# Layer norms by bn_stats with half of the apply on ScalarE, and GpSimd's input split moved one step later, in a four-layer tower on one core

## The chip, the cores and the metric

The kernel runs on one core of a Trainium2 chip. The metric is the device time of one launch in microseconds. The kernel before takes 2118.71 us (median of 3 runs, 2117.16 to 2119.12).

## The reference

The input is 8 sequences of 256 token ids, so 2048 tokens of 128 features. The reference embeds them and runs four layers, each with an attention-like and a feed-forward-like part, and adds each part to the stream `h`. Ahead of every part `h` goes through a layer norm without gain and bias; several parts have a layer norm with gain and bias of their own. The two pieces that the change touches are these:

```python
def _layernorm(x, axis=-1, eps=1e-05):
    m = jnp.mean(x, axis=axis, keepdims=True)
    v = jnp.var(x, axis=axis, keepdims=True)
    return (x - m) / jnp.sqrt(v + eps)
...
def step(h, inp):                      # the GRU of layer 2: 256 steps, hidden size 256, 8 sequences
    xz_t, xr_t, xc_t = inp
    z = jax.nn.sigmoid(xz_t + h @ Wwz.T + bwz)
    r = jax.nn.sigmoid(xr_t + h @ Wwr.T + bwr)
    c = jnp.tanh(xc_t + h * r @ Ww.T + bw)
    h_new = z * h + (1.0 - z) * c
    return (h_new, h_new)
```

## The kernel before

The program is a row of blocks. Each block gives every engine its own list of instructions, with semaphores between them, and ends in a barrier of all engines, so whatever ends last in a block sets when the next one starts. Engines take their own instructions in the order written; nothing reorders them.

**Layer norm (`normalise`, L276).** The 2048 tokens lie as 16 tiles of 128 tokens by 128 features, in 4 groups of 4 tiles. There are 13 norms: eight of the stream (ln0a, ln0f, ln1a, ln1f, ln2a, ln2r, ln3a, ln3f) without gain and bias, and five with them (ln0g, ln1b, ln1g, ln3b, ln3c). VectorE sums each group (L303) and makes the negated mean (L305), for all four groups first. ScalarE squares the centred tiles one by one with an accumulator that sums them (L339). GpSimd scales the sum and adds epsilon (L326), then raises it to the power -0.5 (L328). VectorE, in a second loop over the groups, waits for that and applies (x - mean) * rstd tile by tile (L309); with gain and bias it multiplies and adds over the whole group (L313, L315), and with `onto` it adds the group to `h` (L319). TensorE then transposes the group (L360), and ScalarE copies the transposed group out of PSUM (L345). In ln1b and ln3c the group first comes back from PSUM through ScalarE (L335); in ln1g VectorE first adds two gathered halves to it (L1708).

**The GRU loop (`gru_scan`, L2140).** A loop of 64 turns holds four steps each. In one step TensorE adds products for r, z and c in PSUM (L2200), and ScalarE takes r (L2228), z (L2230, L2231) and the candidate c (L2233). VectorE makes r*h (L2261), splits it in three parts of 16 bits (L2251, L2253), makes z*h (L2264), and a scan gives the new state (L2268), which it splits again (L2251, L2253). GpSimd copies the new state away (L2292), then copies the inputs of three steps ahead into a slot of four (L2279, `now[0]`) and splits them in two subtractions (L2283, `now[1]` and `now[2]`), the second waiting for the first:

```python
for u in range(STEPS):
    n = it * STEPS + u
    pool.wait_ge(h_full, n + 2)
    g.tensor_copy(states[:, :, :, bass.ds(n, 1)]..., h[:, (u + 1) % RH, :, 2]).then_inc(copied, 1)
    copy_inputs(n + AHEAD, (u + AHEAD) % STEPS)
```

TensorE adds the split inputs of the next step to PSUM at the end of a step (`seed`, L2188). The loop's period is the distance of two scans (L2268).

Of the kernel before, what the change touches and what calls it, by code (L numbers as in the profile page):

```python
# [15 lines left out]
P = 128  # L16
D = 128
B, S = 8, 256
N = B * S
NT = N // P  # L20
EPS = 1e-5
# [5 lines left out]
ALU = mybir.AluOpType  # L27
# [248 lines left out]
def normalise(nc, t, name, src, dst, gain=None, bias=None, transposed=None, srcT=None, onto=None, gathered=None):  # L276
# [4 lines left out]
    EACH = NT // GROUPS  # L281
    with ExitStack() as ctx:
        sb = lambda n, s, d=F32: ctx.enter_context(nc.sbuf_tensor(f"{name}_{n}", s, d))
        square, total, negmean, power, rstd = (sb("square", [P, NT, D]), sb("total", [P, NT]), sb("negmean", [P, NT]),
                                               sb("power", [P, NT]), sb("rstd", [P, NT]))
        summed, mean_ready, squared, var_ready, rstd_ready, scaled, gained, normed, turned, turned_back, src_ready, copied = (
            t.sem(f"{name}_{n}") for n in
            ("summed", "mean_ready", "squared", "var_ready", "rstd_ready", "scaled", "gained", "normed", "turned", "turned_back",
             "src_ready", "copied"))
# [6 lines left out]
        def _(dve):  # L296
            v = nc.vector
            for g in range(GROUPS):
# [4 lines left out]
                v.tensor_reduce(group(total, g), group(src, g), X, ALU.add).then_inc(summed, 1)  # L303
                dve.wait_ge(summed, g + 1)
                v.tensor_scalar(group(negmean, g), group(total, g), -1.0 / D, None, ALU.mult).then_inc(mean_ready, 1)  # L305
            for g in range(GROUPS):
                dve.wait_ge(rstd_ready, g + 1)
                for j in range(EACH * g, EACH * g + EACH):
                    last = v.tensor_scalar(dst[:, j], src[:, j], negmean[:, j:j + 1], rstd[:, j:j + 1], ALU.add, ALU.mult)  # L309
                if gain is not None:  # L310
                    last.then_inc(scaled, 1)
                    dve.wait_ge(scaled, g + 1)
# [3 lines left out]
                last.then_inc(normed, 1)  # L316
# [3 lines left out]
            dve.wait_ge(normed, GROUPS)  # L320

        @block.gpsimd
        def _(pool):
            for g in range(GROUPS):
                pool.wait_ge(squared, g + 1)
                nc.gpsimd.tensor_scalar(group(power, g), group(power, g), 1.0 / D, EPS, ALU.mult, ALU.add).then_inc(var_ready, 1)  # L326
                pool.wait_ge(var_ready, g + 1)
                nc.gpsimd.tensor_tensor(group(rstd, g), group(power, g), t.neghalf[:, 0:EACH], ALU.pow).then_inc(rstd_ready, 1)  # L328

        @block.scalar  # L330
        def _(act):
# [4 lines left out]
            for g in range(GROUPS):  # L336
                act.wait_ge(mean_ready, g + 1)
# [1710 lines left out]
STEPS = 4  # L2048
# [577 lines left out]
```

## Time and profile before

| what | value |
|---|---|
| median of 3 runs | 2118.71 us |
| profiled execution, its own time | 2123.34 us |
| profiled execution, span from first to last instruction | 2121.6 us |
| TensorE busy | 1376.7 us (65%) |
| VectorE busy | 1167.4 us (55%) |
| GpSimd busy | 756.2 us (36%) |
| ScalarE busy | 659.8 us (31%) |

PE is TensorE's matmul row, PEld its weight loads, DVE VectorE, ACT ScalarE, POOL GpSimd. A row of the timeline gives the start in us from the span's start, the length in us, the engine, the line of the kernel, the operation, what it writes and reads, how often it stands there in a row, and in brackets how long the engine was idle before and for whom it waited. A row that stands for several instructions gives the start of the first and the length from there to the end of the last.

### The profile page before, as it was taken

How to read it: one execution, taken by the hardware profiler on the slowest of the kernel's cores; microseconds unless marked ns; L12 is line 12 of the kernel's file. 1: busy time of each engine (PE TensorE's matmuls, PEld its weight loads, DVE VectorE, ACT ScalarE, POOL GpSimd, SP SyncE). 2: the span in 40 equal slices, each digit the busy share in tenths (PEclk: the TensorE clock that was granted, in tenths of full speed). 3: DMA queues.
4: the chain of work that ended last, by engine and by line, in shares of the span. 5: the costliest groups of instructions: out<-in, count | busy, mean ns of one | idle time of the engine just before them, and what ended most of it. 6: DMA issues, size and time to landing. Idle time of an engine off the chain costs nothing. (4 is left out here: it accounts for less than half of the span.)

```text
span 2121.6 us, 61904 instructions
## 1 busy us (share of the span) xinstructions
PE 1376.7 (65%) x22870; PEld 1111.6 (52%) x22870; DVE 1167.4 (55%) x3646; ACT 659.8 (31%) x2564; POOL 756.2 (36%) x1544
## 2 busy tenths in 40 slices
PE   0899412357333731299947986888888888888452
PEld 0566302312322421199944663777777777777331
DVE  1455674169316657277765774555555555555663
ACT  1555401134112330044434653222222222222331
POOL 4333304346231020545533553333333333333210
PEclk9999756779665855599977897555555555555565
DMA  6800004400540003189920000000000000000001
GB/s 109 323 2 1 1 12 117 129 1 0 192 125 1 0 8 150 53 260 319 333 73 1 1 2 1 1 0 0 0 0 0 0 0 0 0 0 0 0 0 40
DMA packets 116462, 119.57 MB, mean 56 GB/s; under 512 B 31245, under 2 KB 93266, under 8 KB 116322
## 3 DMA queue, kind: packets, MB, share of 16 engines
q1 hardware_dynamic: 88610, 98.64, 14.7%
q10 hardware_dynamic: 21120, 10.49, 1.6%
q0 software_dynamic: 6656, 9.55, 1.5%
q8 instruction: 34, 0.56, 0.1%
q14 instruction: 42, 0.34, 0.1%
HBM read 87.93 MB, written 34.87 MB: 58 GB/s over the span
## 5 line engine op out<-in xcount | busy, mean ns | idle before, releaser
L2292 POOL COPY r_states<-gs_h 128x16 f32 x256 | 54.3, 212 | 362.7 <-DVE gs_h L2268 362.7
L2283 POOL TENSOR_TENSOR gs_now<-gs_now 128x48 f32<-128x48 f32 x518 | 139.8, 270 | 41.2
L2200 PE MATMUL gs_r<-gs_h,r_wh 128*128 128x8 bf16 x2048 | 98.3, 174 | 84.2 <-DVE gs_h L2268 84.2
L2261 DVE TENSOR_TENSOR gs_rh<-gs_r,gs_h 128x16 f32<-128x16 f32 x256 | 63.1, 246 | 150.6 <-ACT gs_r L2228 150.6
L2268 DVE TENSOR_TENSOR_SCAN gs_h<-gs_weigh,gs_feed 128x48 f32<-128x48 f32 x256 | 65.9, 257 | 126.7 <-ACT gs_feed L2233 126.7
L2228 ACT ACTIVATE gs_r<-gs_r 128x16 f32<-128x16 f32 x256 | 46.8, 183 | 277.1 <-PE gs_r L2200 277.1
L2200 PEld LDWEIGHTS gs_r<-gs_h,r_wh 128*128 128x128 f16 x2048 | 75.4, 105 | 107.4 <-DVE gs_h L2268 107.4
L1518 POOL DMA_INDIRECT expert_rows<-e_yb,e_xb x96 | 95.7, 997 | 94.4 <-DVE e_yb L1653 91.8
L2200 PE MATMUL gs_c<-gs_rleft,r_wh 128*128 128x8 bf16 x3072 | 118.0, 168 | 0.0
L2200 PE MATMUL gs_r<-gs_hleft,r_wh 128*128 128x8 bf16 x3072 | 118.0, 168 | 0.0
L2200 PE MATMUL gs_z<-gs_hleft,r_wh 128*128 128x8 bf16 x3072 | 117.8, 168 | 0.0
L625 POOL TENSOR_TENSOR a_prob<-a_prob,a_inv 128x512 f32<-128x512 f32 x64 | 66.1, 1039 | 109.7 <-DVE a_inv L588 109.7
L1555 PE MATMUL e_ph<-e_xbT,e_w1c 128*128 128x128 f32 x768 | 102.9, 278 | 0.0
L2200 PE MATMUL gs_c<-gs_rh,r_wh 128*128 128x8 bf16 x2048 | 96.2, 170 | 9.8
L2200 PEld LDWEIGHTS gs_c<-gs_rleft,r_wh 128*128 128x128 f16 x3072 | 101.7, 104 | 0.0
L2200 PEld LDWEIGHTS gs_r<-gs_hleft,r_wh 128*128 128x128 f16 x3072 | 101.5, 104 | 0.0
L2200 PEld LDWEIGHTS gs_z<-gs_hleft,r_wh 128*128 128x128 f16 x3072 | 101.5, 104 | 0.0
L1564 PE MATMUL e_py<-f_w,e_hid 128*128 128x128 f32 x768 | 101.5, 275 | 0.0
L1555 PEld LDWEIGHTS e_ph<-e_xbT,e_w1c 128*128 128x128 f32 x768 | 94.7, 194 | 0.0
L1645 DVE TENSOR_SCALAR e_hid<-e_ph,w_e_b 128x128 f32<-128x128 f32 x192 | 58.5, 347 | 65.4 <-PE e_ph L1555 65.3
L1564 PEld LDWEIGHTS e_py<-f_w,e_hid 128*128 128x128 f32 x768 | 93.5, 192 | 0.1
L2200 PE MATMUL gs_z<-gs_h,r_wh 128*128 128x8 bf16 x2048 | 92.0, 172 | 0.0
(537 smaller groups left out, 3804.4 us busy)
## 6 DMA issues: line engine op xcount, KB each, us to landing
f_w<-in_experts_W_dram SPq DMA_DIRECT2D x96, 512.0 KB, 4.9
ex_xb<-sorted_in SPq DMA_DIRECT2D x40, 256.0 KB, 4.6
sorted_out<-ex_yb ACTq DMA_DIRECT2D x40, 256.0 KB, 4.9
tagged_in<-blank SPq DMA_DIRECT2D x12, 528.0 KB, 8.3
e_xb<-tagged_in SPq DMA_DIRECT2D x96, 66.0 KB, 4.6
sorted_in<-zeros SPq DMA_DIRECT2D x12, 512.0 KB, 7.4
f_rows<-expert_rows SPq DMA_DIRECT2D x8, 256.0 KB, 5.2
expert_rows<-e_yb,e_xb POOLq DMA_INDIRECT x96, 4.8
```

Of the source, the lines that this page charges most:

```text
L625: nc.gpsimd.tensor_tensor(p, p, bcast(inv[:, g % 2, e], S), ALU.mult).then_inc(scaled, 1)
L1518: nc.gpsimd.indirect_dma_start(out=t.expert_rows, out_offset=bass.IndirectOffsetOnAxis(ap=xb[:, u, TAG:TAG + 1].bitcast(U32), axis=0), in_ ...
L1555: last = nc.tensor.matmul(ph[u % 2][c // 2][:, P * (c % 2):P * (c % 2) + P], w1c[:, u % KEEP, c], xbT[:, u % 2], start=True, stop=True)
L1564: last = nc.tensor.matmul(py[u % 2][:, 0:D], hid[:, u % 2, c], w2[:, u, c], start=c == 0, stop=c == C - 1)
L1645: last = v.tensor_scalar(hid[:, u % 2, c], ph[u % 2][1][:, P * (c - 2):P * (c - 2) + P], t.w["e_b1"][:, bass.ds(e, 1), c], 0.0, ALU.add, A ...
L2200: last = nc.tensor.matmul(bank[g][i][:, m * B:m * B + B], t.wh_parts[wpart][:, g, k, m * P:m * P + P], parts[hpart][:, k * B:k * B + B], s ...
L2228: nc.scalar.activation(r[:, i], bank[R][i][:], ACT.Sigmoid).then_inc(r_ready, 1)
L2261: v.tensor_tensor(rh[:, i], r[:, i], now_h, ALU.mult).then_inc(rp_ready[0], 1)
L2268: v.tensor_tensor_scan(h[:, nxt].rearrange("p w o -> p (w o)"), weigh[:, i].rearrange("p w o -> p (w o)"), feed[:, i].rearrange("p w o -> ...
L2283: g.tensor_tensor(now[k][:, slot].rearrange("p g w -> p (g w)"), full, full.bitcast(BF16)[:, 1:6 * W:2], ALU.subtract).then_inc(np_ready[k ...
L2292: g.tensor_copy(states[:, :, :, bass.ds(n, 1)].rearrange("p k b o -> p (k b o)"), h[:, (u + 1) % RH, :, 2]).then_inc(copied, 1)
```

## The change

The norm takes mean and variance on VectorE by bn_stats on each tile and bn_aggr on its six numbers. GpSimd adds epsilon, raises to -0.5, and for the first two groups also makes -mean * rstd in two instructions. ScalarE no longer squares; it applies the first two groups as an activation with scale and bias. VectorE applies the last two, and does gain, bias and `onto` for all. In the GRU loop GpSimd, after the copy of the state, splits the inputs that it copied in the step before, and only then copies those of three steps ahead. Before the loop it now copies three slots and splits two, where it copied and split three.

```diff
@@ -279,14 +279,14 @@
 
     GROUPS = 4
     EACH = NT // GROUPS
+    BY_ACT = 2
     with ExitStack() as ctx:
         sb = lambda n, s, d=F32: ctx.enter_context(nc.sbuf_tensor(f"{name}_{n}", s, d))
-        square, total, negmean, power, rstd = (sb("square", [P, NT, D]), sb("total", [P, NT]), sb("negmean", [P, NT]),
-                                               sb("power", [P, NT]), sb("rstd", [P, NT]))
-        summed, mean_ready, squared, var_ready, rstd_ready, scaled, gained, normed, turned, turned_back, src_ready, copied = (
+        stats, mv, rstd, shift = sb("stats", [P, NT, 6]), sb("mv", [P, NT, 2]), sb("rstd", [P, NT]), sb("shift", [P, NT])
+        measured, var_ready, rooted, rstd_ready, scaled, gained, normed, turned, turned_back, src_ready, copied, applied, moved, shifted = (
             t.sem(f"{name}_{n}") for n in
-            ("summed", "mean_ready", "squared", "var_ready", "rstd_ready", "scaled", "gained", "normed", "turned", "turned_back",
-             "src_ready", "copied"))
+            ("measured", "var_ready", "rooted", "rstd_ready", "scaled", "gained", "normed", "turned", "turned_back",
+             "src_ready", "copied", "applied", "moved", "shifted"))
         turn = [ctx.enter_context(nc.psum_tensor(f"{name}_turn{g}", [P, 512], F32)) for g in range(GROUPS)]
         back = [ctx.enter_context(nc.psum_tensor(f"{name}_back{g}", [P, 512], F32)) for g in range(GROUPS)] if srcT is not None else None
         block = ctx.enter_context(nc.Block())
@@ -300,32 +300,48 @@
                     dve.wait_ge(src_ready, g + 1)
                 if gathered is not None:
                     gathered(dve, g)
-                v.tensor_reduce(group(total, g), group(src, g), X, ALU.add).then_inc(summed, 1)
-                dve.wait_ge(summed, g + 1)
-                v.tensor_scalar(group(negmean, g), group(total, g), -1.0 / D, None, ALU.mult).then_inc(mean_ready, 1)
+                for j in range(EACH * g, EACH * g + EACH):
+                    last = v.bn_stats(stats[:, j], src[:, j])
+                last.then_inc(measured, 1)
+                dve.wait_ge(measured, g + 1)
+                for j in range(EACH * g, EACH * g + EACH):
+                    last = v.bn_aggr(mv[:, j], stats[:, j])
+                last.then_inc(var_ready, 1)
             for g in range(GROUPS):
-                dve.wait_ge(rstd_ready, g + 1)
-                for j in range(EACH * g, EACH * g + EACH):
-                    last = v.tensor_scalar(dst[:, j], src[:, j], negmean[:, j:j + 1], rstd[:, j:j + 1], ALU.add, ALU.mult)
+                if g < BY_ACT:
+                    if gain is None and onto is None:
+                        continue
+                    dve.wait_ge(applied, g + 1)
+                else:
+                    dve.wait_ge(rstd_ready, g + 1)
+                    for j in range(EACH * g, EACH * g + EACH):
+                        last = v.tensor_scalar(dst[:, j], src[:, j], mv[:, j, 0:1], rstd[:, j:j + 1], ALU.subtract, ALU.mult)
+                    if gain is not None:
+                        last.then_inc(scaled, 1)
+                        dve.wait_ge(scaled, g - BY_ACT + 1)
                 if gain is not None:
-                    last.then_inc(scaled, 1)
-                    dve.wait_ge(scaled, g + 1)
                     v.tensor_tensor(group(dst, g), group(dst, g), rep(gain, EACH), ALU.mult).then_inc(gained, 1)
                     dve.wait_ge(gained, g + 1)
                     last = v.tensor_tensor(group(dst, g), group(dst, g), rep(bias, EACH), ALU.add)
-                last.then_inc(normed, 1)
+                if gain is not None or g >= BY_ACT:
+                    last.then_inc(normed, 1)
                 if onto is not None:
                     dve.wait_ge(normed, g + 1)
                     v.tensor_tensor(group(onto, g), group(onto, g), group(dst, g), ALU.add)
-            dve.wait_ge(normed, GROUPS)
+            dve.wait_ge(normed, GROUPS if gain is not None else GROUPS - BY_ACT)
 
         @block.gpsimd
         def _(pool):
             for g in range(GROUPS):
-                pool.wait_ge(squared, g + 1)
-                nc.gpsimd.tensor_scalar(group(power, g), group(power, g), 1.0 / D, EPS, ALU.mult, ALU.add).then_inc(var_ready, 1)
                 pool.wait_ge(var_ready, g + 1)
-                nc.gpsimd.tensor_tensor(group(rstd, g), group(power, g), t.neghalf[:, 0:EACH], ALU.pow).then_inc(rstd_ready, 1)
+                nc.gpsimd.tensor_scalar(group(rstd, g), group(mv, g)[:, :, 1], EPS, None, ALU.add).then_inc(rooted, 1)
+                pool.wait_ge(rooted, g + 1)
+                nc.gpsimd.tensor_tensor(group(rstd, g), group(rstd, g), t.neghalf[:, 0:EACH], ALU.pow).then_inc(rstd_ready, 1)
+                if g < BY_ACT:
+                    pool.wait_ge(rstd_ready, g + 1)
+                    nc.gpsimd.tensor_tensor(group(shift, g), group(mv, g)[:, :, 0], group(rstd, g), ALU.mult).then_inc(moved, 1)
+                    pool.wait_ge(moved, g + 1)
+                    nc.gpsimd.tensor_scalar(group(shift, g), group(shift, g), -1.0, None, ALU.mult).then_inc(shifted, 1)
 
         @block.scalar
         def _(act):
@@ -333,17 +349,18 @@
                 for g in range(GROUPS):
                     act.wait_ge(turned_back, g + 1)
                     nc.scalar.activation(group(src, g).rearrange("p j d -> p (j d)"), back[g][:], ACT.Copy).then_inc(src_ready, 1)
-            for g in range(GROUPS):
-                act.wait_ge(mean_ready, g + 1)
+            for g in range(BY_ACT):
+                act.wait_ge(shifted, g + 1)
                 for j in range(EACH * g, EACH * g + EACH):
-                    last = nc.scalar.activation(square[:, j], src[:, j], ACT.Square, bias=negmean[:, j:j + 1],
-                                                accum_out=power[:, j:j + 1])
-                last.then_inc(squared, 1)
+                    last = nc.scalar.activation(dst[:, j], src[:, j], ACT.Identity, bias=shift[:, j:j + 1], scale=rstd[:, j:j + 1])
+                last.then_inc(applied, 1)
             if transposed is not None:
                 for g in range(GROUPS):
                     act.wait_ge(turned, g + 1)
                     nc.scalar.activation(transposed[:, 512 * g:512 * g + 512], turn[g][:], ACT.Copy).then_inc(copied, 1)
                 act.wait_ge(copied, GROUPS)
+            if gain is None:
+                act.wait_ge(applied, BY_ACT)
 
         @block.tensor
         def _(pe):
@@ -355,7 +372,12 @@
                     last.then_inc(turned_back, 1)
             if transposed is not None:
                 for g in range(GROUPS):
-                    pe.wait_ge(normed, g + 1)
+                    if gain is not None:
+                        pe.wait_ge(normed, g + 1)
+                    elif g < BY_ACT:
+                        pe.wait_ge(applied, g + 1)
+                    else:
+                        pe.wait_ge(normed, g - BY_ACT + 1)
                     for k in range(EACH):
                         last = nc.tensor.transpose(turn[g][:, P * k:P * k + P], dst[:, EACH * g + k], t.ident[:])
                     last.then_inc(turned, 1)
@@ -2277,6 +2299,9 @@
             def copy_inputs(step, slot):
 
                 g.tensor_copy(now[0][:, slot], gates[:, :, :, :, slices(step, 1, 1)].rearrange("p g m b o -> p g (m b o)")).then_inc(np_ready[0], 1)
+
+            def split_inputs(step, slot):
+
                 for k in range(1, PARTS):
                     pool.wait_ge(np_ready[k - 1], step + 1)
                     full = now[k - 1][:, slot].rearrange("p g w -> p (g w)")
@@ -2285,6 +2310,8 @@
 
             for step in range(AHEAD):
                 copy_inputs(step, step)
+            for step in range(AHEAD - 1):
+                split_inputs(step, step)
             with pool.Fori(0, S // STEPS) as it:
                 for u in range(STEPS):
                     n = it * STEPS + u
@@ -2292,6 +2319,7 @@
                     g.tensor_copy(states[:, :, :, bass.ds(n, 1)].rearrange("p k b o -> p (k b o)"),
                                   h[:, (u + 1) % RH, :, 2]).then_inc(copied, 1)
 
+                    split_inputs(n + AHEAD - 1, (u + AHEAD - 1) % STEPS)
                     copy_inputs(n + AHEAD, (u + AHEAD) % STEPS)
 
 
```

On GpSimd, in the loop of the GRU, one step stood so before and stands so now. `gs_now` are the input slots, `r_states` the saved states; ISA and REGISTER_ALU rows compute addresses and counts.

```order
L2292 ISA
L2292 COPY r_states<-gs_h 128x16
L2279 ISA
L2279 COPY gs_now<-r_gates 128x48
L2281 REGISTER_ALU
L2283 TENSOR_TENSOR gs_now<-gs_now 128x48 x2
```

The same step of the loop on GpSimd, now:

```order
L2319 ISA
L2319 COPY r_states<-gs_h 128x16
L2306 REGISTER_ALU
L2308 TENSOR_TENSOR gs_now<-gs_now 128x48 x2
L2301 ISA
L2301 COPY gs_now<-r_gates 128x48
```

The two subtractions move ahead of the copy of 48 columns; the number of instructions is the same.

On VectorE, in the norm ln3a (a norm of the stream, written to `xn`), before:

```order
L303 TENSOR_REDUCE ln3a_total<-h 128x4
L305 TENSOR_SCALAR ln3a_negmean<-ln3a_total 128x4
L303 TENSOR_REDUCE ln3a_total<-h 128x4
L305 TENSOR_SCALAR ln3a_negmean<-ln3a_total 128x4
L303 TENSOR_REDUCE ln3a_total<-h 128x4
L305 TENSOR_SCALAR ln3a_negmean<-ln3a_total 128x4
L303 TENSOR_REDUCE ln3a_total<-h 128x4
L305 TENSOR_SCALAR ln3a_negmean<-ln3a_total 128x4
L309 TENSOR_SCALAR xn<-h,ln3a_negmean,ln3a_rstd 128x128 x16
```

The same norm on VectorE, now (`stats` holds six numbers a tile, `mv` mean and variance):

```order
L304 BN_STATS ln3a_stats<-h 128x6 x4
L308 BN_AGGR ln3a_mv<-ln3a_stats 128x2 x4
L304 BN_STATS ln3a_stats<-h 128x6 x4
L308 BN_AGGR ln3a_mv<-ln3a_stats 128x2 x4
L304 BN_STATS ln3a_stats<-h 128x6 x4
L308 BN_AGGR ln3a_mv<-ln3a_stats 128x2 x4
L304 BN_STATS ln3a_stats<-h 128x6 x4
L308 BN_AGGR ln3a_mv<-ln3a_stats 128x2 x4
L318 TENSOR_SCALAR xn<-h,ln3a_mv,ln3a_rstd 128x128 x8
```

Eight small-output instructions become 32, and the sixteen applies become eight.

On GpSimd, in the same norm, the eight instructions (L326 and L328 in turn) become twelve, the first two groups having four each and the last two groups two each:

```order
L337 TENSOR_SCALAR ln3a_rstd<-ln3a_mv 128x4
L339 TENSOR_TENSOR ln3a_rstd<-ln3a_rstd,neghalf 128x4
L342 TENSOR_TENSOR ln3a_shift<-ln3a_mv,ln3a_rstd 128x4
L344 TENSOR_SCALAR ln3a_shift<-ln3a_shift 128x4
L337 TENSOR_SCALAR ln3a_rstd<-ln3a_mv 128x4
L339 TENSOR_TENSOR ln3a_rstd<-ln3a_rstd,neghalf 128x4
L342 TENSOR_TENSOR ln3a_shift<-ln3a_mv,ln3a_rstd 128x4
L344 TENSOR_SCALAR ln3a_shift<-ln3a_shift 128x4
L337 TENSOR_SCALAR ln3a_rstd<-ln3a_mv 128x4
L339 TENSOR_TENSOR ln3a_rstd<-ln3a_rstd,neghalf 128x4
```

The product and the sign of the shift now stand behind the power of groups 0 and 1, ahead of group 2.

## Rows read from the trace of the kernel before

**Rows 1.** Instructions by source line, L2268 and L2261: min/median/max ns, first and last start.

```profile
L2268 DVE TENSOR_TENSOR_SCAN gs_h<-gs_weigh,gs_feed x256: 256/257/259, 1320.8 to 1965.7; 128x48 f32<-128x48 f32 x128
L2261 DVE TENSOR_TENSOR gs_rh<-gs_r,gs_h x256: 179/277/295, 1319.5 to 1964.5; 128x16 f32<-128x16 f32 x128
```

**Rows 2.** Timeline of VectorE in the GRU loop, four steps.

```profile
1500.37 0.26 DVE L2268 TENSOR_TENSOR_SCAN gs_h<-gs_weigh,gs_feed 128x48 f32<-128x48 f32 x1 [0.48 <-ACT gs_feed L2233]
...
1500.88 0.17 DVE L2253 TENSOR_TENSOR gs_hleft<-gs_hleft 128x16 f32<-128x16 f32 x1
1501.64 0.27 DVE L2261 TENSOR_TENSOR gs_rh<-gs_r,gs_h 128x16 f32<-128x16 f32 x1 [0.59 <-ACT gs_r L2228]
...
1502.93 0.26 DVE L2268 TENSOR_TENSOR_SCAN gs_h<-gs_weigh,gs_feed 128x48 f32<-128x48 f32 x1 [0.51 <-ACT gs_feed L2233]
...
1505.49 0.26 DVE L2268 TENSOR_TENSOR_SCAN gs_h<-gs_weigh,gs_feed 128x48 f32<-128x48 f32 x1 [0.51 <-ACT gs_feed L2233]
...
1506.76 0.18 DVE L2261 TENSOR_TENSOR gs_rh<-gs_r,gs_h 128x16 f32<-128x16 f32 x1 [0.59 <-ACT gs_r L2228]
...
1507.95 0.26 DVE L2268 TENSOR_TENSOR_SCAN gs_h<-gs_weigh,gs_feed 128x48 f32<-128x48 f32 x1 [0.48 <-ACT gs_feed L2233]
```

**Rows 3.** Timeline of GpSimd, first and third of the same steps.

```profile
1500.79 0.21 POOL L2292 COPY r_states<-gs_h 128x16 f32 x1 [1.30 <-DVE gs_h L2268]
1500.92 0.26 POOL L2279 COPY gs_now<-r_gates 128x48 f32 x1
1501.27 0.61 POOL L2283 TENSOR_TENSOR gs_now<-gs_now 128x48 f32<-128x48 f32 x2
...
1506.41 0.66 POOL L2283 TENSOR_TENSOR gs_now<-gs_now 128x48 f32<-128x48 f32 x2
```

**Rows 4.** The page, part 5, VectorE in the loop: busy us, mean ns, idle before.

```profile
L2261 DVE TENSOR_TENSOR gs_rh<-gs_r,gs_h 128x16 f32<-128x16 f32 x256 | 63.1, 246 | 150.6 <-ACT gs_r L2228 150.6
```

**Rows 5.** Timeline of GpSimd ahead of the loop, where splits and copies alternate.

```profile
1317.60 0.61 POOL L2283 TENSOR_TENSOR gs_now<-gs_now 128x48 f32<-128x48 f32 x2
1318.15 0.26 POOL L2279 COPY gs_now<-r_gates 128x48 f32<-128x48 f32 x1
```

**Rows 6.** Timeline of VectorE in the norm ln2r.

```profile
1273.72 0.69 DVE L303 TENSOR_REDUCE ln2r_total<-h 128x4 f32<-128x512 f32 x1 [1.19 <-PEq L58]
1274.44 0.17 DVE L305 TENSOR_SCALAR ln2r_negmean<-ln2r_total 128x4 f32<-128x4 f32 x1
1274.52 0.68 DVE L303 TENSOR_REDUCE ln2r_total<-h 128x4 f32<-128x512 f32 x1
...
1282.32 1.11 DVE L309 TENSOR_SCALAR xn<-h,ln2r_negmean,ln2r_rstd 128x128 f32<-128x128 f32 x4 [0.43 <-POOL ln2r_rstd L328]
```

**Rows 7.** Timeline of GpSimd in the norm ln2r.

```profile
1276.38 0.19 POOL L326 TENSOR_SCALAR ln2r_power<-ln2r_power 128x4 f32<-128x4 f32 x1 [10.32 <-ACT ln2r_square L339]
1276.66 1.02 POOL L328 TENSOR_TENSOR ln2r_rstd<-ln2r_power,neghalf 128x4 f32<-128x4 f32 x1
1277.92 0.20 POOL L326 TENSOR_SCALAR ln2r_power<-ln2r_power 128x4 f32<-128x4 f32 x1 [0.24 <-ACT ln2r_square L339]
```

**Rows 8.** Groups by line of VectorE: busy us, mean ns, idle before and releaser.

```profile
L309 DVE TENSOR_SCALAR xn<-h,ln2r_negmean,ln2r_rstd 128x128 f32<-128x128 f32 x16 | 4.5, 342 | 2.0 <-POOL ln2r_rstd L328 2.0
L309 DVE TENSOR_SCALAR l_xf<-xn,ln3b_negmean,ln3b_rstd 128x128 f32<-128x128 f32 x16 | 4.4, 341 | 0.7 <-POOL ln3b_rstd L328 0.7
L309 DVE TENSOR_SCALAR l_xf<-l_x,ln3c_negmean,ln3c_rstd 128x128 f32<-128x128 f32 x16 | 4.4, 340 | 2.0 <-POOL ln3c_rstd L328 2.0
L309 DVE TENSOR_SCALAR xn<-f_out,ln1g_negmean,ln1g_rstd 128x128 f32<-128x128 f32 x16 | 4.4, 339 | 0.0
```

**Rows 9.** Timeline of VectorE in the norm ln0g.

```profile
254.19 1.12 DVE L309 TENSOR_SCALAR f_xf<-xn,ln0g_negmean,ln0g_rstd 128x128 f32<-128x128 f32 x4 [0.71 <-POOL ln0g_rstd L328]
255.34 0.69 DVE L313 TENSOR_TENSOR f_xf<-f_xf,w_f_gain 128x512 f32<-128x512 f32 x1
```

**Rows 10.** VectorE groups by shape: a reduction over twice the columns.

```profile
L725 DVE TENSOR_REDUCE rt_more<-rt_tmp 128x16 f32<-128x1024 f32 x3 | 3.7, 1220 | 0.1
```

## Prediction

> **What bounds the kernel now.** I read the table of busy shares first: no engine is busy over 65% of the span, so the time is a chain through engines and not one engine's load. The widest stretch is the GRU loop. By the rows of its scan it runs from 1320.8 to 1965.7 us, 644.9 us or 30% of the span, and a step takes 644.9 / 255 = 2.529 us [rows 1]. Next I read VectorE's timeline there. A step is a closed ring: the new state (L2268), its split, TensorE's product for r, the sigmoid, r*h (L2261), its split, the product for c, the tanh, the scan. GpSimd isn't in the ring: inputs are prepared three steps ahead.
>
> But the steps don't last alike. Two scans lie 2.56 us apart (1500.37 to 1502.93), two others 2.46 (1505.49 to 1507.95) [rows 2]. In the long step L2261 took 0.27 us, in the short one 0.18 [rows 2]; over all steps it runs from 179 to 295 ns with a median of 277 [rows 1] and a mean of 246 [rows 4]. Its input is there in both cases. GpSimd's timeline says what differs [rows 3]. A row of two L2283 covers 0.61 us, and one of them takes about 0.27, so in the long step the second subtraction starts at 1501.27 + 0.34 = 1501.61, just ahead of L2261 at 1501.64. In the short step the first starts at 1506.41, so the second comes at about 1506.76 or after, L2261 starts at 1506.76 and goes first, and it is the GpSimd pair that is longer, 0.66. Whoever reads first holds the other up: VectorE by about 0.10 us, which is the whole difference of the two periods. The mean of L2261 says how often: (246 - 179) = 67 ns a step on average, and the mean period less the short one, 2.529 - 2.46 = 0.069, says the same.
>
> Around the norms every block ends in a barrier, so a norm's own length counts in full. In ln2r VectorE starts at 1273.72 and ends at 1282.32 + 1.11 = 1283.43, so 9.71 us [rows 6], and then comes a transpose and a copy that the change leaves. That it ends late is GpSimd's and ScalarE's doing: between its four applies, 1.11 us each, VectorE waits for the root (0.43 us before the last) [rows 6], because ScalarE needs 1277.92 - 1276.38 = 1.54 us a group for its squares [rows 7]. Norms with a gain have less waiting and more VectorE work: ln3b waits 0.7 us, ln3c 2.0, ln1g none [rows 8].
>
> **The change, part by part. The loop.** Nothing is added. The two subtractions move ahead of the copy of 48 columns. In the long step the state's copy starts at 1500.79 and the next instruction 0.13 later, at 1500.92 [rows 3]. Now that is the first subtraction; the second follows 0.34 us behind at 1501.26 (the distance that 0.61 - 0.27 gives) and is over at 1501.53, ahead of L2261 at 1501.64. The copy comes last. Ahead of the loop a copy starts 1318.15 - (1317.60 + 0.34) = 0.21 us after a second subtraction [rows 5], so here at about 1501.47, which is 0.17 us ahead of L2261. Two things decide whether that copy now hurts. First, how long a GpSimd instruction stands in the way: the subtraction began 0.03 us ahead of L2261 and cost it 0.09, so it stood in the way for 0.12 us of its 0.27; a copy reads one tensor where the subtraction reads two, so I take at most 0.12, and 0.17 is more. Second, a copy does not seem to hurt: the copy of the state starts at 1500.79 and the split at 1500.88, in the middle of it, takes its usual 0.17 [rows 2, 3]. The first subtraction begins 0.04 us behind that split, which then has gone first. So I count all steps short: 0.067 to 0.069 x 255 = 17.1 to 17.6, I take 17.4 us off. Bounds: nothing off if the copy hits as often as the subtraction did; and 13.0 us added if it holds L2261 in every step till its own end, worked out below. Ahead of the loop the first step's split now waits for three copies in place of one, two more at 0.13 to 0.21 us [rows 3, 5]: 0.4 us added, once.
>
> The Trainium skill (SBUF — State Buffer, Who interferes with whom) has the mechanism: a VectorE instruction with two SBUF inputs and a GpSimd instruction that reads SBUF share one read port, and the second to start is blocked until the first is finished. The trace agrees on who waits and on order. It disagrees on how long: L2261 starting at 1501.64 would by the rule have begun its work at 1501.88 and ended near 2.06, and it ended at 1501.91. By the rule the new copy would be a blocker too, and the sum of the loop would be a loss; that is the first rival.
>
> **The norms, statistics.** For each group VectorE ran one reduction (0.69) and a small operation, 1274.52 - 1273.72 = 0.80 us [rows 6]. Now it runs four bn_stats on 128 columns and four bn_aggr on six. The trace has neither. Let G be the time of a group. A reduction takes 0.69 us for 512 columns [rows 6] and 1.22 for 1024 [rows 10], so 1.04 ns a column and 0.15 fixed, 0.29 for 128. The apply on 128 columns takes 0.342 [rows 8], and four of them 1.11 [rows 6], so 0.257 each in a row. A small operation takes 0.17, and the next starts 0.08 after its start [rows 6]. Low end: bn_stats 3 x 0.20 + 0.29, bn_aggr 3 x 0.08 + 0.17, hand-over 0.04 less 0.09 overlap at the end: G = 1.25. High for the same kind: 3 x 0.26 + 0.34 + 3 x 0.17 + 0.17 less 0.05, G = 1.75. I take 1.45, nearest to the apply for bn_stats and between the two for bn_aggr. Far end: bn_stats passes twice over its tile, 4 x 0.42, and nothing overlaps, bn_aggr 4 x 0.17 and 0.09: G = 2.45.
>
> The Trainium skill (VectorE: DVE Perf Modes, The TRN2 errata) warns that a fixed cost is paid for each instruction, so many small tiles lose; it gives 58 cycles plus one a column. By that estimate G would be 1.1 and the sum 10 us better; the trace's 0.29 and 0.342 for 128 columns stand above its 0.19, so I go by the rows.
>
> **The norms, the chain in the eight of the stream.** GpSimd can start when the first group's statistics are done, G + 0.09, and wakes about 0.16 later (scan end 1500.63, GpSimd 1500.79 [rows 2, 3]). A group cost it 0.28 + 1.02 = 1.30 [rows 7]. For groups 0 and 1 the product (0.28) and the sign (0.14 till the next) come on top, and 0.08 for a wait: 1.80. So GpSimd ends at G + 0.25 + 2 x 1.80 + 2 x 1.30 = G + 6.45, VectorE applies the last group in 1.11 and 0.04: G + 7.6, 9.05 for G = 1.45 where 9.71 stood (I carry G + 7.63). ScalarE's four applies for group 0 start near 3.5 us; four squares with their accumulator reads took 1.54 [rows 7], and applies have no accumulator, so they end by 5.1, hidden behind GpSimd. Change: 8 x (G - 2.08) = -5.0 us. If 4G + 2.26 passes this chain, from G = 1.8, VectorE binds.
>
> **The five with gain.** VectorE binds there. It gains the waits that go (0.7 in ln3b and in ln0g [rows 8, 9], 2.0 in ln3c and the like in ln1b, none in ln1g: 5.4) and two groups of applies, 255.34 - 254.19 = 1.15 each [rows 9], and pays G - 0.80 a group: 5 x (4G - 3.2 - 2.3) - 5.4 = 20G - 32.9, which is -3.9 at G = 1.45. Gain and bias of group 0 wait for ScalarE, ready by 5.1; VectorE is busy with statistics till 5.8.
>
> **Sum.** -17.4 + 0.4 - 5.0 - 3.9 = -25.9 us. The profiled execution took 2123.3 us, 4.6 over the median shown, and would come to 2097.4; from the median of 2118.7 that is about 2093.
>
> **Rivals.** (1) The copy blocks as a whole: it starts at 1501.47 and holds L2261 till its end, 1501.73, plus 0.03, so 0.12 us late in each step. Period 2.46 + 0.12 = 2.58, 255 x 0.051 = +13.0 against before; with the norms and the prologue 2123. For it: the copy reads with a stride across the gates, and L2261 falls inside its 0.26. Against: the split inside the state's copy took its usual 0.17. (2) The loop gains nothing because collisions only change partner: 2118.7 - 8.9 + 0.4, about 2110. For it: GpSimd's starts wander by some 0.04 us. Against: the slack is 0.05 or more. (3) The slower one: bn_stats is dear. With G over 1.8 all norms hang on VectorE: 8 x (4G - 7.45) + 20G - 32.9 = 52G - 92.5. It eats the loop's 17.0 at G = 2.1, and the kernel is slower by 0.2% (4.2 us) from G = 2.19; at 2.45 it is +34.9 - 17.0, so 2137. For it: 32 instructions in place of 8, and a variance needs the mean. Against: no single-input row of VectorE with 128 columns takes over 0.35. (4) The loop as forecast, norms at the cheap end, G = 1.25: 28G less 49.5 gives -14.5, so 2087.
>
> **How the numbers follow.** Forecast 0.68, 2093; rival 4, 0.08; rival 2, 0.09; rival 1, 0.07 (on either side of no change); rival 3, 0.08. 0.2%, some 4 us, is about what a measurement of this kernel tells from no change. Faster: 0.68 + 0.08 + 0.09 = 0.85. Same: 0.05, mostly rival 1. Slower: 0.10. Range 2085 to 2114: cheap statistics below, a loop with little gain above; rivals 1 and 3 are left out.
>
> **What would show it.** L2261's successor with minimum and mean both near 180 ns, and scans 2.46 us apart throughout; a mean of 246 means rival 2, near 300 in each step rival 1. bn_stats to bn_stats near 0.23 us, a group near 1.45 us, and in stream norms VectorE waiting for GpSimd's root ahead of the last two groups; if it never waits, rival 3. ln2r should last about 9.1 us from VectorE's first instruction to its last where 9.71 stood. I am wrong if the copy in its new place lengthens any VectorE instruction, or if a group of statistics takes over 1.8 us.

## Result: 2093.7 us, 1.2% faster, and the profile after

| | before | after |
|---|---|---|
| median | 2118.04 us (2117.16 to 2119.12) | 2093.73 us (2092.93 to 2094.08) |
| profiled execution, span | 2121.6 us | 2091.7 us |
| VectorE busy | 1167.4 us | 1145.1 us |
| ScalarE busy | 659.8 us | 620.8 us |
| GpSimd busy | 756.2 us | 763.2 us |

The ratio is 0.9884, with a 95% interval of 0.9867 to 0.9902. The forecast was 2093.

In the GRU loop the answer to [rows 1] is this view by source line of the kernel after (min/median/max ns, first and last start). L2290 is the scan, L2283 is r*h.

```profile
L2290 DVE TENSOR_TENSOR_SCAN gs_h<-gs_weigh,gs_feed x256: 256/257/259, 1309.9 to 1937.6; 128x48 f32<-128x48 f32 x128
L2283 DVE TENSOR_TENSOR gs_rh<-gs_r,gs_h x256: 179/181/188, 1308.7 to 1936.4; 128x16 f32<-128x16 f32 x128
```

The spread of r*h, 179 to 295 ns before, is gone: every one is short. A step takes (1937.6 - 1309.9) / 255 = 2.462 us where 2.529 stood, and the loop is 17.2 us shorter. The timeline of GpSimd and of VectorE in one step of the kernel after answers to [rows 2, 3]:

```profile
1499.84 0.21 POOL L2319 COPY r_states<-gs_h 128x16 f32 x1 [1.50 <-DVE gs_h L2290]
1500.00 0.61 POOL L2308 TENSOR_TENSOR gs_now<-gs_now 128x48 f32<-128x48 f32 x2
1500.55 0.26 POOL L2301 COPY gs_now<-r_gates 128x48 f32 x1
...
1500.67 0.18 DVE L2283 TENSOR_TENSOR gs_rh<-gs_r,gs_h 128x16 f32<-128x16 f32 x1 [0.58 <-ACT gs_r L2250]
```

In this step the copy of 48 columns begins 0.12 us ahead of r*h, over the loop 0.11 to 0.14 us in all but 12 steps, and r*h takes its 0.18. How narrow that is, the experiments show.

The norm ln2r, timeline of the kernel after, VectorE, GpSimd and ScalarE ([rows 6, 7] are its lines of before):

```profile
1264.36 0.87 DVE L304 BATCH_NORM_STATS2 ln2r_stats<-h 128x6 f32<-128x128 f32 x4 [1.20 <-PEq L58]
1265.26 0.38 DVE L308 BATCH_NORM_AGGREGATE ln2r_mv<-ln2r_stats 128x2 f32<-128x6 f32 x4
1265.56 0.84 DVE L304 BATCH_NORM_STATS2 ln2r_stats<-h 128x6 f32<-128x128 f32 x4
1265.73 0.23 POOL L337 TENSOR_SCALAR ln2r_rstd<-ln2r_mv 128x4 f32<-128x4 f32 x1 [9.04 <-DVE ln2r_mv L308]
1266.04 1.04 POOL L339 TENSOR_TENSOR ln2r_rstd<-ln2r_rstd,neghalf 128x4 f32<-128x4 f32 x1
...
1267.72 1.65 ACT L355 ACTIVATE xn<-h,ln2r_shift,ln2r_rstd 128x128 f32<-128x128 f32 x4 [6.23 <-POOL ln2r_shift L344]
1267.77 0.23 POOL L337 TENSOR_SCALAR ln2r_rstd<-ln2r_mv 128x4 f32<-128x4 f32 x1
...
1271.18 1.12 DVE L318 TENSOR_SCALAR xn<-h,ln2r_mv,ln2r_rstd 128x128 f32<-128x128 f32 x4 [2.03 <-POOL ln2r_rstd L339]
...
1272.51 1.11 DVE L318 TENSOR_SCALAR xn<-h,ln2r_mv,ln2r_rstd 128x128 f32<-128x128 f32 x4 [0.21 <-POOL ln2r_rstd L339]
```

VectorE is done with the statistics early and then stands idle for 2.03 us until GpSimd's root of group 2. The norm takes 1272.51 + 1.11 - 1264.36 = 9.26 us where 9.71 stood. A group of statistics takes 1265.56 - 1264.36 = 1.20 us, later 1.17. GpSimd needs 1267.77 - 1265.73 = 2.04 us for a group that ScalarE applies.

Where the time went, read from the trace of each profiled execution: the 13 norms (each from VectorE's first instruction to the last of any engine, so with its transposes and copies), the loop (first to last scan), and the rest, which no kernel here changes:

| kernel | span | norms | loop | rest |
|---|---|---|---|---|
| before | 2121.6 | 178.4 | 644.9 | 1298.3 |
| after | 2091.7 | 169.7 | 627.7 | 1294.3 |
| loop_only | 2106.3 | 178.4 | 628.3 | 1299.6 |
| norms_only | 2112.6 | 169.8 | 647.2 | 1295.6 |
| act0 | 2092.5 | 172.1 | 628.1 | 1292.3 |
| act1 | 2098.8 | 165.6 | 632.1 | 1301.1 |
| before_pad | 2111.3 | 178.4 | 631.2 | 1301.7 |
| after_pad | 2107.8 | 169.7 | 645.8 | 1292.3 |
| inter | 2094.7 | 169.8 | 628.0 | 1296.9 |
| best | 2079.1 | 159.8 | 627.5 | 1291.8 |

The norms repeat within 0.1 us from run to run. The rest wanders by 10 us, in stages that nothing touched. So the parts are read from the traces, and a difference of a few microseconds between two medians is not pressed. Of the 29.9 us between the profiled spans of before and after, 8.7 are the norms, 17.2 the loop, and 4.0 lie in that wandering rest; the medians differ by 24.3.

### The profile page after: what moved, and what is told of

It is laid out like the page before. It is cut to its first block and busy times, and to the rows that moved or that the text cites. A ratio compares the mean times of both kernels' runs of the same rounds, so it can differ in the third digit from the quotient of the medians.

```text
span 2091.7 us, 61858 instructions
## 1 busy us (share of the span) xinstructions
PE 1370.4 (66%) x22870; PEld 1114.4 (53%) x22870; DVE 1145.1 (55%) x3854; ACT 620.8 (30%) x2252; POOL 763.2 (36%) x1594
## 5 line engine op out<-in xcount | busy, mean ns | idle before, releaser
L2290 DVE TENSOR_TENSOR_SCAN gs_h<-gs_weigh,gs_feed 128x48 f32<-128x48 f32 x256 | 65.8, 257 | 123.0 <-ACT gs_feed L2255 123.0
L2283 DVE TENSOR_TENSOR gs_rh<-gs_r,gs_h 128x16 f32<-128x16 f32 x256 | 46.3, 181 | 150.6 <-ACT gs_r L2250 150.6
```

The lines of the kernel that those rows point to most:

```text
L2283: v.tensor_tensor(rh[:, i], r[:, i], now_h, ALU.mult).then_inc(rp_ready[0], 1)
L2290: v.tensor_tensor_scan(h[:, nxt].rearrange("p w o -> p (w o)"), weigh[:, i].rearrange("p w o -> p (w o)"), feed[:, i].rearrange("p w o -> ...
```

## Experiments

The kernel before was run again beside them: median 2119.72 us beside loop_only, norms_only, act0 and act1, and 2118.22 beside before_pad, after_pad, inter and best. The ratios are against these. In the fences, `...` stands for lines left out.

**loop_only and norms_only: each half alone.** The first has `gru_scan` of after in the kernel before:

```diff
+            def split_inputs(step, slot):
...
             for step in range(AHEAD):
                 copy_inputs(step, step)
+            for step in range(AHEAD - 1):
+                split_inputs(step, step)
...
+                    split_inputs(n + AHEAD - 1, (u + AHEAD - 1) % STEPS)
                     copy_inputs(n + AHEAD, (u + AHEAD) % STEPS)
```

> The GRU loop of the change, the layer norms of before. Theory (the loop's gain is L2261 no longer meeting a GpSimd subtraction, and it adds to the norms' gain): L2261 at 181 ns in every step, scans 2.46 us apart, 17 us off 2118, so about 2101. Rival (the shorter loop needs the norms' change too, or the parts overlap): less than 12 us off, or scans still 2.5 us and more apart.

Measured: 2108.89 us, ratio 0.9953 (0.9937 to 0.9968). In its trace the loop is 628.3 us, 16.6 shorter than before, and r*h runs from 179 to 193 ns. In the trace the theory stands: a step takes 2.46 us. But the median moved by 10.8 us only, where 17 were expected, and under 12 was what I had given the rival. The two profiled executions lie 15.3 us apart, the loop 16.6 shorter and the rest 1.3 longer. Single runs of before spread over 10 us (2112.9 to 2122.9), and its profiled execution, 2123.3, was above them all; this can hide the difference, but that it does is not shown.

The second has `normalise` of after in the kernel before:

```diff
-                v.tensor_reduce(group(total, g), group(src, g), X, ALU.add).then_inc(summed, 1)
+                for j in range(EACH * g, EACH * g + EACH):
+                    last = v.bn_stats(stats[:, j], src[:, j])
...
```

> The layer norms of the change, the GRU loop of before. Theory: the 13 norms together are 8.7 us shorter in the two traces (178.4 to 169.7 us), the loop stays at 2.53 us a step; 7 to 9 us off 2118, so about 2110. Rival (the norms gave nothing outside their own blocks, or cost elsewhere): under 4 us off.

Measured: 2114.50 us, ratio 0.9975 (0.9960 to 0.9990), 5.2 us off where 7 to 9 were expected. The norms are 169.8 us, as in the kernel after. But the loop of before took 647.2 us here, its mean r*h 256 ns where it was 246: here r*h took over 220 ns in 190 of 256 steps, in the trace of before in 164. No line of the loop differs between the two. The medians of the two halves sum to 16 us, the whole gave 24 to 26. The traces do sum: 8.6 and 16.6 against 8.7 and 17.2. What is missing lies in the rest and in how often before collides; I can't assign it further.

**before_pad: later by added work.** To the loop of before a memset is added, behind the copy of the state, into a tile that nobody reads:

```diff
+        pad = sb("pad", [P, 24])
...
+                    g.memset(pad[:], 0.0)
                     copy_inputs(n + AHEAD, (u + AHEAD) % STEPS)
```

> The kernel before with one thing added: a small memset of GpSimd (24 columns, a tile nothing reads) between the copy of the state and the copy of the inputs, in each step of the loop. It can only make GpSimd later. Theory (port collision: what counts is whether the second subtraction begins just ahead of L2261): the subtraction now begins some 0.05 us later, at 1.29 to 1.32 us after the scan where L2261 begins at 1.265, so L2261 goes first and takes 180 ns; scans 2.46 us apart, some 17 us faster than before by added work, near 2101 to 2103. Rival (the gain came from GpSimd's order and shorter chain, not from where it collides): as before or slower, L2261 at 250 ns or more.

Measured: 2107.08 us, ratio 0.9939 (0.9923 to 0.9956), the loop 631.2 us, 13.7 shorter than before, with more work in it. That is 3.3 us short of the 17 expected. By lines in the loop (busy us, mean ns):

```profile
L2254 DVE TENSOR_TENSOR gs_hleft<-gs_hleft 128x16 f32<-128x16 f32 x255 | 47.5, 186 | 8.8
...
L2262 DVE TENSOR_TENSOR gs_rh<-gs_r,gs_h 128x16 f32<-128x16 f32 x255 | 46.1, 181 | 149.0 <-ACT gs_r L2229 149.0
```

r*h (L2262 here) is at 181 ns: the collision is the cause, not the order of GpSimd's work nor the length of its chain. The second subtraction now begins 0.04 us behind r*h on average. But the loop is not at 2.46 us a step, it is at 2.475. The first row says why: the split of the new state (L2254 here) has a mean of 186 where 175 stood. This is one step in four, from the timelines of VectorE and GpSimd:

```profile
1405.95 0.21 POOL L2293 COPY r_states<-gs_h 128x16 f32 x1 [1.32 <-DVE gs_h L2269]
...
1406.03 0.18 DVE L2254 TENSOR_TENSOR gs_hleft<-gs_hleft 128x16 f32<-128x16 f32 x1
...
1407.98 0.26 DVE L2269 TENSOR_TENSOR_SCAN gs_h<-gs_weigh,gs_feed 128x48 f32<-128x48 f32 x1 [0.48 <-ACT gs_feed L2234]
...
1408.48 0.21 POOL L2293 COPY r_states<-gs_h 128x16 f32 x1 [1.38 <-DVE gs_h L2269]
...
1408.49 0.22 DVE L2254 TENSOR_TENSOR gs_hleft<-gs_hleft 128x16 f32<-128x16 f32 x1
...
1410.49 0.26 DVE L2269 TENSOR_TENSOR_SCAN gs_h<-gs_weigh,gs_feed 128x48 f32<-128x48 f32 x1 [0.48 <-ACT gs_feed L2234]
```

Where the copy of the state (16 columns) begins 0.08 us ahead of the split, the split takes 0.18; where it begins 0.01 ahead, 0.22, and the step takes 2.51 us. So a copy does stand in the way; it is only a matter of how far ahead it begins.

**after_pad: the copy pushed towards r*h.** A memset of 64 columns stands ahead of the copy of the kernel after:

```diff
                     split_inputs(n + AHEAD - 1, (u + AHEAD - 1) % STEPS)
+                    g.memset(pad[:], 0.0)
                     copy_inputs(n + AHEAD, (u + AHEAD) % STEPS)
```

> The kernel after with a memset of 64 columns on GpSimd between the split and the copy of the inputs, so that the copy begins later, at 1.19 to 1.24 us after the scan in place of 1.13, just ahead of L2261 at 1.265. Theory A (a copy of 48 strided columns stands in L2261's way for some 0.125 us from its start, as a subtraction does; in the kernel after it is clear of it by 0.01 us): L2261 at 230 to 280 ns, scans 2.51 to 2.56 us apart, 13 to 25 us slower than the kernel after. Theory B (my prediction: a copy does not seem to hurt, only subtractions do): L2261 stays at 181 ns, scans 2.46 us apart, same time as the kernel after.

Measured: 2109.54 us, ratio 0.9955 (0.9940 to 0.9970), the loop 645.8 us, 18.1 more than after. Timelines of GpSimd and VectorE, one step:

```profile
1502.26 0.61 POOL L2309 TENSOR_TENSOR gs_now<-gs_now 128x48 f32<-128x48 f32 x2
1502.81 0.15 POOL L2324 MEMSET gs_pad<- 128x64 f32 x1
1502.90 0.26 POOL L2302 COPY gs_now<-r_gates 128x48 f32 x1
...
1502.94 0.25 DVE L2284 TENSOR_TENSOR gs_rh<-gs_r,gs_h 128x16 f32<-128x16 f32 x1 [0.58 <-ACT gs_r L2251]
```

The copy begins 0.04 to 0.05 us ahead of r*h, and r*h takes 0.25 in place of 0.18; over the loop its mean is 252 ns. Theory A holds, and my prediction's "a copy does not seem to hurt" falls. Sorting the steps of the traces by how far ahead the copy begins gives the length of the obstacle. In after_pad: 0.03 to 0.04 us ahead, r*h takes 266 ns; 0.04 to 0.05 ahead, 254; 0.05 to 0.06 ahead, 244. In act1 (below): 0.09 to 0.10 ahead, 206; 0.10 to 0.11 ahead, 193; 0.12 and more, 181. Each time the lead and the delay add up to 0.12 us (113 to 125 ns over all these steps). A subtraction of 48 columns gives the same sum, 0.12, in before: 0.01 to 0.02 ahead, 286 ns; 0.04 to 0.05 ahead, 256. The memset, which reads nothing, began 0.13 us ahead of r*h and so tells nothing on that.

**inter: the copy between the subtractions.**

```diff
-                    split_inputs(n + AHEAD - 1, (u + AHEAD - 1) % STEPS)
+                    split_inputs(n + AHEAD - 1, (u + AHEAD - 1) % STEPS, [1])
                     copy_inputs(n + AHEAD, (u + AHEAD) % STEPS)
+                    split_inputs(n + AHEAD - 1, (u + AHEAD - 1) % STEPS, [2])
```

The list names which of the two subtractions is made.

> The kernel after with the copy of the inputs between the two subtractions, in place of behind them. The copy fills the wait for the first subtraction, and the second should begin at about 1.00 to 1.05 us after the scan, 0.2 ahead of L2261 where the copy had 0.13. Theory A (the kernel after stands at the edge, and where GpSimd wanders by more than 0.01 us it loses some ns a step, as in the run with one group on ScalarE, where the mean of L2261 was 190): L2261 at 180 ns throughout, scans at 2.460 to 2.462, 0 to 5 us faster than the kernel after. Rival (nothing is lost there): the same within 1 us.

Measured: 2092.24 us, ratio 0.9871 (0.9855 to 0.9888), the loop 628.0 us, r*h 179 to 182 ns. GpSimd's timeline, one step:

```profile
1500.70 0.21 POOL L2319 COPY r_states<-gs_h 128x16 f32 x1 [1.61 <-DVE gs_h L2290]
1500.86 0.27 POOL L2308 TENSOR_TENSOR gs_now<-gs_now 128x48 f32<-128x48 f32 x1
1501.07 0.26 POOL L2301 COPY gs_now<-r_gates 128x48 f32 x1
1501.29 0.27 POOL L2308 TENSOR_TENSOR gs_now<-gs_now 128x48 f32<-128x48 f32 x1
```

The copy fills the wait between the subtractions, so the chain's last instruction begins 0.59 us after the first in place of 0.71, and has 0.25 us to r*h where the copy of the kernel after had 0.13. Beside the kernel after this is no measurable gain (the rival holds), but it takes the loop off the edge.

**act0 and act1: how much of the norm on ScalarE.**

```diff
-    BY_ACT = 2
+    BY_ACT = 0          # act0; act1 has 1
```

> The kernel after with no group applied on ScalarE, all four on VectorE (and so no shift made on GpSimd). Theory A (ScalarE's half is what keeps the norms with gain short; in the stream norms it buys nothing, because GpSimd's two further instructions cost what VectorE saves): stream norms 9.3 us as in the kernel after (4.7 of statistics and 4.6 of applies), norms with gain 0.8 us longer at least, in all some 4 us slower than the kernel after, 2098. Rival B (the half on ScalarE is a loss altogether, since its applies take 0.41 us each and wait for the shift): the same time as the kernel after or less, 2090 to 2094.

Measured: 2095.56 us, ratio 0.9896 (0.9869 to 0.9922). The median lies between what the theory (2098) and the rival (2090 to 2094) would have. Beside the kernel after it is slower in the norms by 2.4 us in all, and what I expected of the parts was half wrong. Stream norms got shorter, 8.88 us from first to last of VectorE where 9.27 stood. VectorE never waits; its rows in ln2r:

```profile
1265.31 0.87 DVE L304 BATCH_NORM_STATS2 ln2r_stats<-h 128x6 f32<-128x128 f32 x4 [1.21 <-PEq L58]
...
1270.02 4.16 DVE L318 TENSOR_SCALAR xn<-h,ln2r_mv,ln2r_rstd 128x128 f32<-128x128 f32 x16
```

Sixteen applies in a row take 4.16 us, 0.26 each, where I had reckoned 4 x 1.15. Norms with a gain got longer: ln0g 14.69 where 13.91 stood, ln1b 17.59 for 16.10, ln1g 21.95 for 19.64. So ScalarE's half hurts the eight norms of the stream and pays in the five with gain.

> The kernel after with one group, the first, applied on ScalarE and three on VectorE. Theory A (GpSimd's chain of epsilon, power, product and sign binds the stream norms: 2.04 us for a group that ScalarE applies, 1.33 for one that VectorE applies): GpSimd ends 0.7 us earlier, stream norms 8.6 us where 9.27 stood, norms with gain unchanged within 0.2, so 5 to 6 us faster than the kernel after, 2088. Rival B (VectorE's added apply of 1.15 us eats that, since the statistics end only at 4.7 us): stream norms 9.3 us, the kernel at 2094 or slower.

Measured: 2100.69 us, ratio 0.9921 (0.9891 to 0.9951). In the stream norms theory A holds: 8.58 us. The norms with gain did not all stay as they were, ln1b took 16.81 us where 16.10 stood and ln1g 20.79 for 19.64, and all norms together are 165.6, 4.1 less than in the kernel after. Yet the kernel is slower. Its loop took 632.1 us, 4.4 more, though no line of it differs, and its rest was 1301.1. Its rows in the loop, by lines:

```profile
L2283 DVE TENSOR_TENSOR gs_rh<-gs_r,gs_h 128x16 f32<-128x16 f32 x256 | 48.7, 190 | 150.2 <-ACT gs_r L2250 150.2
L2275 DVE TENSOR_TENSOR gs_hleft<-gs_hleft 128x16 f32<-128x16 f32 x256 | 47.1, 184 | 8.9
```

Both are above their 181 and 175: in one step of four the copy of the state began 0.01 to 0.02 us ahead of the split, where it is 0.07 to 0.10 elsewhere, and the copy of 48 columns 0.09 to 0.10 ahead of r*h, and both were held up. Why GpSimd started later in this kernel stays open.

**best: GpSimd's chain shortened too.** The loop is that of inter. VectorE adds epsilon and turns the sign of the mean, GpSimd is left with the power and one product.

```diff
+                v.tensor_scalar(group(rstd, g), group(mv, g)[:, :, 1], EPS, None, ALU.add).then_inc(var_ready, 1)
+                if g < BY_ACT:
+                    v.tensor_scalar(group(shift, g), group(mv, g)[:, :, 0], -1.0, None, ALU.mult).then_inc(var_ready, 1)
...
-                nc.gpsimd.tensor_scalar(group(rstd, g), group(mv, g)[:, :, 1], EPS, None, ALU.add).then_inc(rooted, 1)
-                pool.wait_ge(rooted, g + 1)
...
-                    nc.gpsimd.tensor_scalar(group(shift, g), group(shift, g), -1.0, None, ALU.mult).then_inc(shifted, 1)
```

> The loop of the run above, and in the norms epsilon and the sign of the mean made by VectorE (one small instruction a group, two for the groups of ScalarE), so that GpSimd does the power alone, and the product for two groups. Theory (GpSimd's chain of 2.04 us a group for groups 0 and 1 and 1.33 for 2 and 3 binds the stream norms and, through the shift, the start of gain in ln0g and ln3b): chain 1.4 and 1.05 to 1.1 a group, VectorE's statistics 1.17 to 1.4 a group; stream norms 7.8 us where 9.27 stood, ln0g 13.1 where 13.91, in all 10 to 15 us less than the kernel after, 2080. Rival (VectorE binds already, so more work on it lengthens the norms): stream norms 9.3 or more, 2093 or slower.

Measured: 2081.44 us, ratio 0.9825 (0.9809 to 0.9842), the fastest of all and 12.3 us under the kernel after, whose interval it does not touch. Its norms take 159.8 us, 9.9 less than after. Timeline of ln2r, VectorE, GpSimd and ScalarE:

```profile
1258.34 0.86 DVE L304 BATCH_NORM_STATS2 ln2r_stats<-h 128x6 f32<-128x128 f32 x4
1258.51 1.02 POOL L341 TENSOR_TENSOR ln2r_rstd<-ln2r_rstd,neghalf 128x4 f32<-128x4 f32 x1 [9.31 <-DVE ln2r_shift L313]
...
1259.81 0.86 DVE L304 BATCH_NORM_STATS2 ln2r_stats<-h 128x6 f32<-128x128 f32 x4
1259.85 3.18 ACT L355 ACTIVATE xn<-h,ln2r_shift,ln2r_rstd 128x128 f32<-128x128 f32 x8 [5.83 <-POOL ln2r_shift L344]
1259.98 1.01 POOL L341 TENSOR_TENSOR ln2r_rstd<-ln2r_rstd,neghalf 128x4 f32<-128x4 f32 x1 [0.17 <-DVE ln2r_shift L313]
...
1262.59 2.36 DVE L322 TENSOR_SCALAR xn<-h,ln2r_mv,ln2r_rstd 128x128 f32<-128x128 f32 x8
```

The wait of 2.03 us in VectorE is gone; now GpSimd waits for VectorE (0.17). Stream norms take 8.07 us (7.8 expected), ln0g 13.42 (13.1 expected). ln1b and ln1g are longer than in the kernel after, 16.31 for 16.10 and 20.66 for 19.64: there VectorE has little slack in the kernel after (waits of 0.25 and 0.35 us in ln1b) or none (ln1g), and in ln1g the six small instructions count in full. With no or one group on ScalarE this version was not run.

## Why the prediction was right, step by step

The forecast of 2093 was met by 0.7 us. Of that the loop's part is earned, though by a hair; the norms' part is in good measure luck, since two errors cancelled in their sum.

- **The loop, -17.4 us forecast, -17.2 in the trace.** The mechanism of the gain was right: a GpSimd subtraction that begins just ahead of r*h holds it up. before_pad shows it as cause, with no change of order. after_pad puts the collision back in another place and loses the gain.
- **"At most 0.12, and 0.17 is more" and "a copy does not seem to hurt".** The first claim, on the length of the obstacle, was right at 0.12 us. The lead was mis-sized: the copy begins 0.13 us ahead of r*h and not 0.17, since the subtractions start 0.03 later than reckoned and r*h a little earlier; the copy follows the second one in 0.21, as reckoned. The second claim was wrong. The state's copy had not hurt only because it begins 0.08 ahead, and 16 columns stand in the way for less: in before_pad it began 0.01 ahead and cost 0.04 to 0.05. So the gain hung on 0.01 us of slack that I had put at 0.05, and that it held is luck. In the 54 steps where the copy begins 0.11 to 0.12 us ahead, r*h already takes up to 188 ns. I had named a lengthened VectorE instruction as a sign of being wrong, and by a few nanoseconds it is there. Rival 1 (the copy holds VectorE to its own end) is out: even in after_pad r*h lost 0.07 and not 0.2.
- **Ahead of the loop, +0.4.** The first seed of TensorE came 1.42 us after GpSimd's first copy where it was 1.13: +0.3.
- **G, 1.45 forecast, 1.17 to 1.20 measured.** Below my low end of 1.25. bn_stats takes 274 ns and four take 0.87 us, bn_aggr 157 ns and four take 0.38. The estimate of G = 1.1 from the Trainium skill's figure (VectorE: DVE Perf Modes, The TRN2 errata) came nearer than my choice, though the 0.19 us that it comes to for one bn_stats is the distance of two starts in this trace (0.19 to 0.21), not the length of one (274 ns).
- **The eight stream norms, -5.0 forecast, -3.8 measured** (9.05 us forecast, 9.26 in ln2r; ln0a -0.7, the other seven -0.43 to -0.46 each). The chain was named rightly: VectorE waits for GpSimd's root. Two errors cancelled in part: G was 0.27 too long, and GpSimd's group was too short, 2.04 us where I had 1.80, as each of its small dependent steps took 0.29 to 0.33 from start to start and I had given the last 0.14.
- **The five with gain, -3.9 forecast, -4.8 measured.** "VectorE binds there" was wrong for ln0g, ln3b and ln3c, which all end at 13.91 us: -0.07 us for the first two, and -1.6 for ln3c where the same reckoning at the measured G gives -2.8. VectorE waits 0.25 and 1.08 us there for ScalarE, whose four applies take 1.65 us, not the 1.54 I gave as a bound. ScalarE in turn had waited 0.85 us for GpSimd's shift, and GpSimd's last step of it took 0.71 us where 0.24 is usual: it began 0.07 us behind VectorE's two-input product with the gain and ended 0.09 us after it. These rows of the kernel after show it:

```profile
252.72 0.69 DVE L323 TENSOR_TENSOR f_xf<-f_xf,w_f_gain 128x512 f32<-128x512 f32 x1 [0.25 <-ACT f_xf L355]
252.79 0.71 POOL L344 TENSOR_SCALAR ln0g_shift<-ln0g_shift 128x4 f32<-128x4 f32 x1
253.54 1.65 ACT L355 ACTIVATE f_xf<-xn,ln0g_shift,ln0g_rstd 128x128 f32<-128x128 f32 x4 [0.85 <-POOL ln0g_shift L344]
...
255.22 0.69 DVE L323 TENSOR_TENSOR f_xf<-f_xf,w_f_gain 128x512 f32<-128x512 f32 x1 [1.08 <-ACT f_xf L355]
```

  ln1b (-2.3), ln3c (-1.6) and ln1g (-0.9) made up for it.
- **The norms' sum, -8.9 forecast, -8.7 measured: luck.** With the measured G of 1.18 my own formulas give 8 x (1.18 - 2.08) = -7.2 and 20 x 1.18 - 32.9 = -9.3, so -16.5. Statistics cheaper by 7.6 us than forecast were eaten by what I had too short or left out: GpSimd's small steps in the stream norms, and the wait for ScalarE and GpSimd in those with gain.
- **The Trainium skill's rule of the shared port** (SBUF — State Buffer, Who interferes with whom) holds in who blocks whom, copies included. In the loop's traces a GpSimd instruction that comes first blocks for 0.12 us with 48 columns and not for the 0.26 us of the instruction. The other way round the trace agrees with the whole length: in ln0g GpSimd's small step ended only after VectorE's product of 0.69 us.

## What to carry to other kernels

In a tight ring of short VectorE instructions, look at when GpSimd's instructions begin relative to those with two SBUF inputs; one of 48 columns that begins just ahead costs up to 0.11 us a step, and moving it away, even later by added work, is worth most of what removing it is (before_pad got 13.7 of 17.2 us). The block goes both ways: a GpSimd step behind a long two-input VectorE instruction waits it out (0.71 us in place of 0.24 in ln0g). Judge such a placement by its slack in the trace, since starts wander by tens of nanoseconds. When squares or statistics move off one engine, follow the small dependent steps on the next: each cost GpSimd 0.3 us, and moving them to the engine that had slack gave more than the half of the applies on ScalarE.

## What the hardware showed that I had not expected

- A GpSimd instruction that reads 48 columns stood in the way of a two-input VectorE instruction for 0.12 us from its start, whether it read one tensor or two, over leads from 0.01 to 0.11 us; one with 16 columns for 0.055 to 0.058. Its reported span was 0.26 and 0.21 us.
- A VectorE instruction that begins first wins. In the loop, with 16 columns, GpSimd's then took up to 0.05 us longer (319 ns at most, where 266 is usual); in ln0g, ln3b and ln3c, behind 512 columns, GpSimd's small steps took 0.64 to 0.71 us where 0.23 to 0.24 is usual.
- Applies on ScalarE with a scale and a bias taken from memory took 3.18 us for eight and 1.65 for four, 0.40 us each and more, where sixteen in a row on VectorE took 0.26 each.
- bn_stats on 128 columns of fp32 takes 274 ns and can start every 0.20 us, about the 0.29 us that a reduction of that size should take by the slope of [rows 6, 10].
